# A two-layer transformer with routed experts on one core: the slots of cross-attention arranged anew

## The chip, the cores and the metric

The kernel runs on one NeuronCore of a Trainium2 chip. A core has five engines that run their own instruction streams and meet through semaphores: TensorE (PE, matrix products), VectorE (DVE), ScalarE (ACT), GpSimd (POOL) and SyncE (SP, which here only issues transfers). The metric is the device time of one execution in microseconds (us), the median of three runs. A profile is one further execution, recorded by the hardware profiler.

## The reference

Input x is 2 x 1024 tokens of width 256, and the context is 2 x 154 rows of width 256. All arithmetic is float32. Shortened to what is computed:

```python
def xattn(x, context, Wq, bq, Wk, bk, Wv, bv, Wo, bo, causal):   # 16 heads of depth 16
    q, k, v = x @ Wq.T + bq, context @ Wk.T + bk, context @ Wv.T + bv
    scores = einsum('bhtd,bhcd->bhtc', heads(q), heads(k)) / sqrt(16)
    if causal:                                  # layer 1: token t sees context rows 0..t
        scores = where(triu(ones(T, C), k=1), -inf, scores)
    return merge(einsum('bhtc,bhcd->bhtd', softmax(scores), heads(v))) @ Wo.T + bo

def ffn0(x):    # 9 experts of 704, the two best of sigmoid(x @ gate.T + bias), weights normalised
    return sum_e weight_e(x) * ((silu(x @ w1[e].T) * (x @ w3[e].T)) @ w2[e].T)

def ffn1(x):    # 8 experts of 1024, the two experts and their weights are inputs
    return sum_k w_k * (gelu(x @ u1[e_k]) @ u2[e_k]) + bias

x = x + xattn0(layernorm(x), context); x = x + ffn0(layernorm(x))
x = x + xattn1(layernorm(x), context, causal); x = x + ffn1(layernorm(x))
```

## The kernel before

The 2048 tokens are 16 tiles of 128; attention takes them two at a time, so a layer has 8 units of 256 tokens, 4 for each batch. The activations X stay in SBUF. After attention the tokens are written to DRAM sorted by expert (an indirect DMA, L511), the feed-forward part walks over tiles of sorted tokens (L954, L963), and layer 1 gathers its two results per token back (L494).

Attention is a loop over slots (L869). Slot k works at once on several units in different steps, and each engine has its own hand-written list of steps per slot; nothing reorders them afterwards. On TensorE slot k does the scores of unit k (16 matmuls, L745; DVE takes the peak of each, L1400, and two PSUM banks alternate), for unit k-1 the turned peaks and the scores once more in turned form (L777 to L784, followed by the exponentials on ACT, L1062), for unit k-2 the products with the values and the sums (`weigh`, L804) and the output projection (L814), for unit k-3 in layer 0 the second norm's transposes, gates and ranks for routing, and for unit k+1 the queries. ACT and DVE do the first norm of unit k+2 in the same slot.

A matmul here is float32 rounded to fp32r, so queries, keys and peaks are split into a high and a low part that are contracted together: 96 rows are high, high and low of two heads. The queries are made with tokens on partitions (L722, 4 matmuls per unit), DVE adds bias and scale (L1385), ACT writes the high part twice (L1037), POOL the low part (L500), and TensorE turns them with 16 transposes (`q_turned`, helper line L639), which ACT copies out in four pieces (L1046) into qT. Three qT buffers rotate.

`weigh(u, a)` handles four head pairs: 24 matmuls for values, sums and tails (the last 26 context rows), twice. ACT then makes 1/sum as exp(-ln) of each half (L1069, L1074), DVE normalises (L1420). The exponentials have one buffer of 10 x 512 columns, so the exponential of a unit waits until `weigh` has read the same columns of the unit before.

In layer 1 the units 0 and 4 have the causal mask. For their scores DVE adds it (L1397) before each peak; for the turned scores TensorE adds it with a matmul by the identity (L784).

Attention's buffers and the experts' second weight matrices share one arena in SBUF. What lies below attention's buffers may be loaded early: 7 of 9 experts in layer 0 (768 KB each, L366), 5 of 8 in layer 1 (1024 KB each). The other 2 and 3 are issued by SP once attention is done, in SP's queue ahead of the first sorted tile of tokens (L397). A queue's transfers of one engine are issued in program order.

## Time and profile before

| | us |
|---|---|
| median of 3 runs (1002.66 to 1002.74) | 1002.73 |
| the profiled execution | 1002.89 |
| its span, first to last instruction | 1001.4 |

| engine | busy us | share of the span | instructions |
|---|---|---|---|
| PE (matmul) | 869.9 | 87% | 6606 |
| PEld (weight load) | 729.2 | 73% | 6607 |
| DVE | 350.2 | 35% | 1013 |
| ACT | 366.3 | 37% | 748 |
| POOL | 235.4 | 24% | 298 |

The mean granted clock of TensorE is 0.918. The span divides at the first scores of a layer (41.2 and 607.8 us), at the end of layer 0's routing (231.4), at the end of attention of layer 1 (813.0) and at the first sorted tile's transposes of either feed-forward part (about 247 and 824.6). PE's matmuls are pipelined: the start of one to the start of the next is what it takes of the engine, and its own duration is longer. A bracket behind a row is the idle time before it and the instruction or transfer that ended it.

### The profile page before, as it was taken

To read this page: it belongs to the slowest core of one execution; us is meant where nothing else is said; L and a number is where in the kernel's file an instruction comes from. 1 tells how busy PE (TensorE), PEld (TensorE's weight loads), DVE (VectorE), ACT (ScalarE), POOL (GpSimd) and SP (SyncE) were. 2 spreads that over 40 slices of the span, in tenths; PEclk is the share of its full clock that TensorE was granted. 3 is DMA by queue.
4 is the path that set the end of the run, shared out by engine and by line. 5 is a ranking of instruction groups with operands and counts; after the bars stand their busy time and mean duration, and the time that the engine had idled before them with its cause. 6 is when DMAs were issued, how large, how long until landed. Compare 5 with 4: busy or idle time off the path is not lost. (4 is left out here: it accounts for less than half of the span.)

```text
span 1001.4 us, 18861 instructions
## 1 busy us (share of the span) xinstructions
PE 869.9 (87%) x6606; PEld 729.2 (73%) x6607; DVE 350.2 (35%) x1013; ACT 366.3 (37%) x748; POOL 235.4 (24%) x298
## 2 busy tenths in 40 slices
PE   6689999973999999999999872898888849999996
PEld 3367777652988899999999641676565629999995
DVE  5266676533311121222122153875755300000000
ACT  2467777641211112121212124476665612222220
POOL 3121133322033200000000342434424001323322
PEclk9589999995999999999999955599899969999999
DMA  7500001106567666656666121121100075666561
GB/s 250 226 1 1 2 27 38 41 25 226 210 205 206 205 222 233 226 204 217 237 225 242 63 102 63 63 86 43 41 24 23 6 304 165 195 166 202 163 199 22
DMA packets 36590, 135.20 MB, mean 135 GB/s; under 512 B 7984, under 2 KB 21296, under 8 KB 26800
## 3 DMA queue, kind: packets, MB, share of 16 engines
q1 hardware_dynamic: 26208, 115.58, 33.2%
q0 software_dynamic: 10320, 18.79, 7.2%
q8 instruction: 39, 0.64, 0.3%
q14 instruction: 23, 0.19, 0.1%
HBM read 115.45 MB, written 18.90 MB: 134 GB/s over the span
## 5 line engine op out<-in xcount | busy, mean ns | idle before, releaser
L954 PE MATMUL bank<-xtT,arena 128*128 128x128 f32 x2496 | 292.4, 277 | 0.0
L954 PEld LDWEIGHTS bank<-xtT,arena 128*128 128x128 f32 x2496 | 287.4, 194 | 0.1
L963 PE MATMUL bank<-arena,hidT 128*128 (+1 forms) x848 | 193.7, 379 | 1.5 <-DVE xy L1606 0.8
L963 PEld LDWEIGHTS bank<-arena,hidT 128*128 128x128 f32 x848 | 156.3, 190 | 20.9 <-issue 2.3
L745 PE MATMUL bank<-fast 96*128 96x308 f32 x256 | 95.0, 385 | 33.6 <-DVE nmax L1400 32.4
L1400 DVE TENSOR_REDUCE nmax<-bank 128x2 f32<-128x308 f32 x224 | 102.3, 470 | 58.2 <-PE bank L745 57.0
L1062 ACT ACTIVATE arena<-bank 128x512 f32<-128x512 f32 x160 | 90.4, 598 | 12.0 <-PE bank L777 6.7
L745 PEld LDWEIGHTS bank<-fast 96*128 96x128 f32 x256 | 51.0, 204 | 57.5 <-DVE nmax L1400 39.0
L1181 ACT COPY xtT<-bank 128x256 f32<-128x256 f32 x63 | 23.5, 372 | 182.2 <-PE bank L639 182.2
L588 POOL DMA_DIRECT2D ffn<-xy x40 | 22.0, 549 | 285.6 <-DVE xy L1603 285.6
L639 PE MATMUL bank<-ident,arena 128*96 128x128 f32 (+2 forms) x384 | 74.1, 307 | 15.0 <-ACT fast L1046 4.8
L1591 DVE TENSOR_TENSOR hidT<-arena,bank 128x512 f32<-128x512 f32 x40 | 27.5, 688 | 143.3 <-PE bank L954 143.3
L639 PEld LDWEIGHTS bank<-ident,arena 128*96 128x96 f32 (+2 forms) x384 | 49.0, 142 | 35.1 <-issue 17.1
L1606 DVE TENSOR_SCALAR xy<-bank,wt 128x256 f32<-128x256 f32 x23 | 11.1, 484 | 170.0 <-PE bank L963 170.0
L500 POOL TENSOR_TENSOR arena<-hidT,arena 128x256 fp32r<-128x256 f32 x32 | 23.3, 728 | 186.0 <-ACT arena L1037 186.0
L777 PE MATMUL bank<-fast 128*128 128x256 f32 x256 | 59.3, 311 | 3.5 <-ACT arena L1062 3.5
L804 PE MATMUL bank<-arena 128*32 128x256 f32 x768 | 51.3, 403 | 2.7 <-ACT arena L1062 2.7
L1046 ACT CAST fast<-bank 96x512 fp32r<-96x512 f32 x64 | 37.4, 584 | 40.1 <-PE bank L639 40.1
L639 PE MATMUL bank<-ident,xy 128*128 128x128 f32 x126 | 25.4, 285 | 29.6 <-DMA xy<-rows 29.6
L1198 ACT ACTIVATE hidT<-bank 128x512 f32<-128x512 f32 x46 | 27.5, 597 | 63.9 <-PE bank L954 63.9
L1190 ACT ACTIVATE arena<-bank 128x128 f32<-128x128 f32 x40 | 11.1, 278 | 100.7 <-PE bank L954 100.7
L616 POOL DMA_INDIRECT out<-xy,wt x23 | 36.8, 1601 | 46.3 <-DVE xy L1606 42.0
(194 smaller groups left out, 1036.3 us busy)
## 6 DMA issues: line engine op xcount, KB each, us to landing
arena<-in_w SPq DMA_DIRECT2D x40, 1408.0 KB, 6.1
arena<-in_u SPq DMA_DIRECT2D x31, 1024.0 KB, 4.9
xy<-rows SPq DMA_DIRECT2D x63, 128.0 KB, 4.9
arena<-in_w SPq DMA_DIRECT2D x9, 768.0 KB, 10.8
ffn<-xy POOLq DMA_DIRECT2D x40, 128.0 KB, 3.8
rows<-xtT SPq DMA_DIRECT2D x17, 128.0 KB, 4.7
pack<-in_pack SPq DMA_DIRECT2D x2, 1024.0 KB, 7.1
out<-X SPq DMA_DIRECT2D x2, 1024.0 KB, 10.9
```

The source lines that it names most:

```text
L616: g.indirect_dma_start(orows, bass.IndirectOffsetOnAxis(ap=wt[:, u, 1:2].bitcast(U32), axis=0), yt[:, u, :], None, compute_op=ALU.add).the ...
L639: return t.transpose(dst, src, ident[0:n, 0:n])
L745: t.matmul(bS[n % 2][:, 0:HP * C], qT[0:PK, U % 3, j, x * P:(x + 1) * P], kblk[0:PK, u // UB, j].rearrange("p h c -> p (h c)"), start=True ...
L777: i = t.matmul(dst, kblk[:, b, m, k, 0:P], qT[:, U % 3, m, :], start=True, stop=not more)
L804: m = t.matmul(bO[a][g * TC:(g + 1) * TC, half * UN:(half + 1) * UN], w, rows, start=k == 0, stop=k == HP)
L954: m = t.matmul(dst, w[:, k, n * P:(n + 1) * P], xtT[:, u, k, :], start=k == 0, stop=k == KC - 1)
L963: m = t.matmul(mY[:, 0:D], hidT[:, u, c * P:(c + 1) * P], arena[:, bass.ds(e * SW[L] + c * D, D)], start=c == 0, stop=c == nk - 1)
L1046: a.copy(qT[0:PK, U % 3, 4 * half:4 * half + 4, x * P:(x + 1) * P], bT[0:PK].rearrange("p (j n) -> p j n", j=4)).then_inc(s["qT_cp"], 1)
L1062: a.activation(probs[:, m], bE[(ME * U + m) % 2][:], ACT.Exp).then_inc(s["exped"], 1)
L1198: a.activation(hidT[:, u, j * 4 * P:(j + 1) * 4 * P], mG[3 * u + j][:], ACT.Gelu).then_inc(s["acted"], 1)
L1400: inc(v.tensor_reduce(nmax[:, x, HP * j:HP * (j + 1)], src, AX.X, ALU.max, negate=True), "maxed")
L1591: inc(v.tensor_tensor(hidT[:, u, 0:4 * P], acts[:, 0:4 * P], mG[3 * u + 1][:], ALU.mult), "hided")
```

## The change

- Queries are made turned at once: the weights are the stationary operand and the normed tokens move (4 matmuls), ACT adds bias and scale (`q_full`, two instructions), POOL writes the high part (`q_high`) and the low part (`q_low`), each 128x512. No transposes. The rows that the scores contract are brought into place by DMA: SP writes both parts into a DRAM tensor `queries` (two of 256 KB) and reads them into three groups of 32 rows of qT (three of 256 KB; high goes to two groups).
- The exponentials have two buffers. The early region shrinks by one buffer: 4 of 9 and 3 of 8 experts are loaded early.
- `weigh` works first on the sums of both halves, then on the values of both; the sums' logarithm, its exponential and the normalisation are one instruction each for both halves. Tails contract 64 rows instead of 128.
- The causal mask of the scores is added by TensorE, one more matmul per score in the masked units; the masks are built once, in layer 0.
- The scaling of both norms goes from ACT to POOL (one tensor_scalar per tile; the shift goes), and the two norms of a slot share their reciprocal roots. Routing of unit k-3 becomes unit k-4, and there is one slot more.
- Values of both batches and the second batch's turned keys are made in slot 0 instead of before it. The selection rows (`choosers`) are written in layer 0 only. Layer 1's gathered results have two buffers.

The constants, the transfers on SP, and the new steps (shortened):

```diff
-FIRST, LAST = -2, NU + 3
+FIRST, LAST = -2, NU + 4
-EARLY = [(SECOND - PT) // n for n in SW]
+EARLY = [(SECOND - 2 * PT) // n for n in SW]
...
+            def queries_in(L, u):
+                U = NU * L + u
+                sp.wait_ge(s["q_high"], U + 1)
+                if U >= 3:
+                    sp.wait_ge(s["st_mm"], ME * (U - 2))
+                for part in range(2):
+                    if part == 1:
+                        sp.wait_ge(s["q_low"], U + 1)
+                    sp.dma_start(qd[part].rearrange("(a p) n -> p a n", a=2), qhl[:, part]).then_inc(s[f"q_out{part}"], 16)
+                for part in range(2):
+                    sp.wait_ge(s[f"q_out{part}"], 16 * (U + 1))
+                    for row in ((0, TC), (2 * TC,))[part]:
+                        sp.dma_start(qT[row:row + TC, U % 3].bitcast(F32), qd[part].rearrange("(j r) n -> r j n", j=NS)
+                                     ).then_inc(s["qT_in"], 16)
...
+                def scale1(u):
+                    gp.wait_ge(s["rstds"], nth_norm(L, u - 2))
...
+                    for x in range(UT):
+                        g.tensor_scalar(xn[:, x], X[:, UT * u + x], mv[:, 0, x, 0:1], rstd[:, 0, x:x + 1], ALU.subtract, ALU.mult
+                                        ).then_inc(s["xn1"], 1)
...
+                def q_high(u):
+                    U = NU * L + u
+                    gp.wait_ge(s["qf_in"], 2 * U + 2)
+                    if U > 0:
+                        gp.wait_ge(s["qT_in"], QIN * U)
+                    g.tensor_copy(qhl[:, 0].bitcast(F32R), qf).then_inc(s["q_high"], 1)
+                def q_low(u):
+                    gp.wait_ge(s["q_high"], NU * L + u + 1)
+                    g.tensor_tensor(qhl[:, 1].bitcast(F32R), qf, qhl[:, 0], ALU.subtract).then_inc(s["q_low"], 1)
...
                 def scores(u, i):
-                    if j % 4 == 0:
-                        pe.wait_ge(s["qT_cp"], 2 * T + j // 4 + 1)
+                    if i == 0:
+                        pe.wait_ge(s["qT_in"], QIN * (U + 1))
...
+                    if more:
+                        o = P - x * P
+                        m = t.matmul(dst, identr, causal[:, o:o + C].unsqueeze(1).broadcast_to((P, HP, C)), start=False, stop=True)
...
+                def q_full(u):
+                    ac.wait_ge(s["q_mm"], U + 1)
+                    if U > 0:
+                        ac.wait_ge(s["q_low"], U)
+                    for a_ in range(2):
+                        a.activation(qf[:, a_], bT[:, a_ * UN:(a_ + 1) * UN], ACT.Identity, bias=bq[:, a_:a_ + 1], scale=SCALE
+                                     ).then_inc(s["qf_in"], 1)
```

The new list of TensorE's steps in a slot, from the second slot on:

```diff
+                        on(a, scores, 0)
+                        on(a, scores, 1)
+                        on(e, maxima_turned)
+                        on(n, norm_turned)
+                        on(p, weigh, 0)
+                        on(a, scores, 2)
+                        on(a, scores, 3)
+                        on(e, scores_turned, 0)
+                        on(n, queries)
...
+                        on(p, weigh, 1)
```

TensorE before, the first half of a steady slot of layer 0. L639 with bank4 turns normed tokens, then peaks; L745 are scores, L722 the queries, L804 `weigh`, L777 the turned scores:

```order
L639 MATMUL bank4<-ident,hidT 128x128 x4
L745 MATMUL bank0<-fast 128x308
L804 MATMUL bank5<-arena 32x256 x12
L804 MATMUL bank5<-arena,onm 32x256 x8
L804 MATMUL bank5<-arena,ont 32x256 x4
L745 MATMUL bank1<-fast 128x308
L639 MATMUL bank4<-ident,arena 128x128 x2
L745 MATMUL bank0<-fast 128x308
L722 MATMUL bank7<-pack,hidT 128x256 x2
L804 MATMUL bank6<-arena 32x256 x12
```

The same place after. L733 turns (with `last` the peaks, with `hidT` the tokens), L890 and L896 are `weigh`, L831 the scores, L866 the turned scores, L816 the queries:

```order
L733 MATMUL last<-ident,arena 128x128 x2
L733 MATMUL bank<-ident,hidT 128x128 x4
L890 MATMUL weighed<-arena,ont 32x256 x8
L896 MATMUL weighed<-arena,onm 32x256 x16
L831 MATMUL bank<-fast 128x308 x2
L866 MATMUL bank<-fast 128x256 x2
L816 MATMUL bank<-hidT,pack 128x256 x4
L831 MATMUL bank<-fast 128x308
```

The peaks are turned before the tokens, the sums stand alone ahead of the third score, and all four query matmuls stand together behind the first turned scores, with half of `weigh` ahead of them and half behind.

POOL before, one slot's round (L500 the low part of the queries, L511 the scatter of routed tokens, L485 the output bias):

```order
L500 TENSOR_TENSOR arena<-hidT,arena 128x16x16 x2
L511 DMA rows<-arena,idx 19584x256 x4
L485 TENSOR_TENSOR X<-X,pack 128x512
L500 TENSOR_TENSOR arena<-hidT,arena 128x16x16 x2
```

And after (L598 the scatter, L584 the high part, L588 the low part, L556 and L569 the scaling of first and second norm, L537 the output bias):

```order
L598 DMA rows<-arena,idx 19584x256 x4
L584 CAST arena<-hidT 128x512
L588 TENSOR_TENSOR arena<-hidT,arena 128x512
L556 TENSOR_SCALAR hidT<-X,mv,rstd 128x256 x2
L569 TENSOR_SCALAR arena<-X,mv,rstd 128x256 x2
```

POOL's round has five more vector instructions, and the scatter now stands ahead of the queries' parts.

## Rows read from the trace of the kernel before

**Rows 1.** Windows by stage: busy time (instructions) of each engine, granted clock, DMA.
```profile
core 0: us, PE busy (x) PEld busy (x) DVE busy (x) ACT busy (x) POOL busy (x), PEclk, DMA share, GB/s
41.20:231.40 190.20, 165.45 (x1496) 123.93 (x1494) 111.35 (x413) 129.67 (x251) 47.52 (x53) 0.94 0.06 22
231.40:247.10 15.70, 1.08 (x4) 0.74 (x5) 7.36 (x28) 0.37 (x1) 3.93 (x4) 0.50 0.74 251
563.90:607.80 43.90, 27.23 (x118) 15.23 (x118) 16.01 (x40) 14.78 (x27) 21.03 (x30) 0.63 0.23 75
607.80:813.00 205.20, 167.09 (x1402) 119.48 (x1402) 119.27 (x313) 114.85 (x221) 64.05 (x68) 0.87 0.17 55
813.00:824.60 11.60, 1.11 (x4) 0.74 (x5) 0.02 (x1) 0.37 (x1) 0.00 (x0) 0.50 0.99 389
```

**Rows 2.** Timeline of PE, a steady slot of layer 0 (start us, us): its two first rows.
```profile
96.31 1.50 PE L804 MATMUL bank<-arena 128*32 128x256 f32 x24
...
116.52 1.50 PE L804 MATMUL bank<-arena 128*32 128x256 f32 x24
```

**Rows 3.** Timeline of PE, a steady slot of layer 1.
```profile
676.26 1.50 PE L804 MATMUL bank<-arena 128*32 128x256 f32 x24
...
678.99 0.41 PE L745 MATMUL bank<-fast 96*128 96x308 f32 x1
...
679.61 1.03 PE L722 MATMUL bank<-pack,hidT 128*128 128x256 f32 x4
680.56 1.50 PE L804 MATMUL bank<-arena 128*32 128x256 f32 x24
...
690.48 0.60 PE L639 MATMUL bank<-ident,arena 128*96 128x128 f32 x4
690.83 0.48 PE L777 MATMUL bank<-fast 128*128 128x256 f32 x2
...
696.15 1.50 PE L804 MATMUL bank<-arena 128*32 128x256 f32 x24
```

**Rows 4.** Groups by line and shape: ACT and POOL (busy us, mean ns, idle before).
```profile
L1069 ACT ACTIVATE arena<-bank 128x256 f32<-128x256 f32 x32 | 12.1, 379 | 37.0 <-PE bank L804 36.9
L543 POOL CAST fast<-arena 128x256 fp32r<-128x256 f32 x1 | 0.4, 395 | 0.0
L500 POOL TENSOR_TENSOR arena<-hidT,arena 128x256 fp32r<-128x256 f32 x32 | 23.3, 728 | 186.0 <-ACT arena L1037 186.0
```

**Rows 5.** DMA issues: count, KB each, median us from issue to landing.
```profile
cT<-in_ctxt SPq DMA_DIRECT2D x1, 308.0 KB, 3.1
...
rows<-xtT SPq DMA_DIRECT2D x17, 128.0 KB, 4.7
```

**Rows 6.** Timeline of PE: two scores that waited for a peak in a masked slot.
```profile
703.31 0.62 PE L745 MATMUL bank<-fast 96*128 96x308 f32 x1 [4.36 <-DVE nmax L1400]
...
730.13 0.41 PE L745 MATMUL bank<-fast 96*128 96x308 f32 x1 [2.96 <-DVE nmax L1400]
```

**Rows 7.** Windows: the 3.5 us that follow each of these two waits.
```profile
703.30:706.80 3.50, 3.23 (x8) 2.07 (x8) 2.32 (x8) 1.86 (x5) 0.00 (x0) 0.50 0.02 5
730.10:733.60 3.50, 3.31 (x36) 2.15 (x40) 1.42 (x7) 2.31 (x7) 0.00 (x0) 1.00 0.00 0
```

**Rows 8.** Timeline of ACT, layer 1's prologue.
```profile
600.99 4.38 ACT L1111 CAST fast<-sel 32x2464 fp32r<-32x2464 f32 x2
```

**Rows 9.** Timeline of POOL and DVE: an addition and a difference beside it.
```profile
106.93 1.29 POOL L485 TENSOR_TENSOR X<-X,pack 128x512 f32<-128x512 f32 x1
...
107.04 1.21 DVE L1413 TENSOR_TENSOR arena<-nmax,arena 128x16 fp32r<-128x16 f32 x1
```

**Rows 10.** Around layer 0's first sorted tile: SP and PE timeline, then a window.
```profile
243.34 1.49 SPq L397 DMA_DIRECT2D xy<-rows  x2
...
245.47 0.66 PE L639 MATMUL bank<-ident,xy 128*128 128x128 f32 x2 [14.07 <-DMA xy<-rows]
...
236.00:241.00 5.00, 0.00 (x0) 0.00 (x0) 3.24 (x14) 0.00 (x0) 0.96 (x1) 0.50 0.97 368
```

More of the change, by code:

```diff
@@ L246, in program, with banks @@
         sel2 = pack[:, 1024:1024 + 2 * NT * E0]
-        bank = [ctx.enter_context(nc.psum_tensor(f"bank{i}", [P, 512], F32)) for i in range(8)]
+        def banks(name, n):
+            t = ctx.enter_context(nc.psum_tensor(name, [P, n * 512], F32))
+            return [t[:, i * 512:(i + 1) * 512] for i in range(n)], t
+        low_banks, _ = banks("bank", 5)
+        weighed, both_halves = banks("weighed", 2)
+        bank = low_banks + weighed + banks("last", 1)[0]
         bS = bank[0:2]
@@ L301, in routed, with norms, nth_norm @@
         def routed(L, u):
-            return L == 0 or u is not None and u < UB
+            return u is not None and (L == 0 or u < UB)
+        def norms(L, k):
+            g = unit_at(k, 3)
+            return unit_at(k, -2), g if routed(L, g) else None
+        def nth_norm(L, k):
+            return sum(any(u is not None for u in norms(l, j)) for l in range(L + 1)
+                       for j in range(FIRST, LAST if l < L else k + 1))
         def expert_tiles(eng, L, step):
@@ L413, in ffn @@
                 expert_tiles(sp, L, step)
+            def queries_in(L, u):
[12 more added lines that the diff above has]
+                                     ).then_inc(s["qT_in"], 16)
+            for u in range(NU):
+                queries_in(0, u)
             sp.wait_ge(s["cnt_mm"], 1)
@@ L421, in _ @@
             sp.dma_start(pack[:, PACK1:PACK], pack1[:, PACK1:PACK]).then_inc(s["packed2"], 16)
-            for e in range(EARLY[1]):
-                sp.wait_ge(s["gathered"], 64 * (e + 1))
-                experts(1, e, e + 1)
+            for u in range(NU):
+                if u < EARLY[1]:
+                    sp.wait_ge(s["combined"], UT * (u + 1))
+                    experts(1, u, u + 1)
+                queries_in(1, u)
             ffn(1)
@@ new lines, in scale2 @@
+                def scale2(u):
+                    U = NU * L + u
+                    gp.wait_ge(s["rstds"], nth_norm(L, u + 3))
+                    if U >= 2:
+                        gp.wait_ge(s[f"scattered{U % 2}"], 64 * (U // 2))
+                        gp.wait_ge(s["x2T_mm"], min(U - 1, NU))
+                    if U == 0:
+                        gp.wait_ge(s["masks"], MASKS)
+                    for x in range(UT):
+                        g.tensor_scalar(xn2[:, U % 2, x], X[:, UT * u + x], mv[:, 1, x, 0:1], rstd[:, 1, x:x + 1], ALU.subtract, ALU.mult
+                                        ).then_inc(s["xn2s"], 1)
@@ L580, in attention @@
                         add_bo(f)
-                    if L == 1 and unit_at(k, -3) is not None:
-                        gather(k + 3)
+                    if L == 1 and routed(L, r):
+                        add_fb(r)
             def ffn0():
@@ new lines, in exponent, with sums_ln @@
+                    if u == 1 and m == 0:
+                        ac.wait_ge(s["v_cp"], 4 * (L + 1) * NB)
+                    a.activation(probs[:, u % 2, m], bE[(ME * U + m) % 2][:], ACT.Exp).then_inc(s["exped"], 1)
+                def sums_ln(u):
+                    U = NU * L + u
+                    ac.wait_ge(s["pv_mm"], U + 1)
+                    if U > 0:
+                        ac.wait_ge(s["oT_in"], U)
+                    a.activation(recs, bOs[:, :, 1], ACT.Ln).then_inc(s["ln_s"], 1)
@@ L1167, in attention @@
-                    on(e, exponent, 9)
-                    if p is not None and routed(L, p):
-                        scale2(p)
+                    if k == 0:
+                        xnT_out(1)
+                        if L == 0:
+                            choosers(0)
+                        q_full(1)
+                        rstd_of(k)
+                        if L == 0:
+                            choosers(1)
+                            ac.wait_ge(s["masks"], 6)
+                            for i in range(P // TC):
+                                a.copy(maskT[i * TC:(i + 1) * TC], early_masks[1][0:TC]).then_inc(s["masks"], 1)
+                    else:
+                        on(n, xnT_out)
+                        on(e, m_out)
+                        on(e, exponent, 0)
+                        on(n, q_full)
+                        on(e, exponent, 1)
+                        on(r, x2T_out)
+                        on(e, exponent, 2)
+                        on(k, rstd_of)
+                        on(p, sums_ln)
+                        on(p, sums_out)
+                        on(e, exponent, 3)
+                        on(e, exponent, 4)
+                        on(e, exponent, 5)
+                        on(e, exponent, 6)
+                        on(e, exponent, 7)
+                        on(e, exponent, 8)
+                        on(e, exponent, 9)
```

755 lines of the change are left out of this document (353 added, 402 removed).

## The prediction

> **What bounds the kernel now.** I read the windows by stage first [rows 1]. They divide the profiled execution's span of 1001.4 us, which lies 1.5 us below that execution's time of 1002.89; the median is 0.16 lower still. The change touches attention: layer 0's slots with their routing (190.2 us), the wait for the first sorted tile (15.7), layer 1's prologue (43.9), its slots (205.2) and the second such wait (11.6), together 466.6 us, and the 41.2 us ahead of the first score. The other 493.6 us, the two feed-forward parts, run the same code, and I leave them as they are.
>
> The timeline of TensorE comes next. A steady slot lasts from one `weigh` to the next: 116.52 - 96.31 = 20.2 us in layer 0 [rows 2], and 696.15 - 676.26 = 19.9 us in layer 1 [rows 3]. In both, PE is at work nearly all the time, so PE's list is the bound and what leaves it shortens the slot. In layer 1's slots as a whole PE is busy 167.1 of 205.2 us with a mean clock of 0.87 [rows 1]: the missing time lies in the first slots and in the masked ones, where a score waited 4.36 and 2.96 us for a peak [rows 6].
>
> **PE's list.** What goes are 16 transposes in four groups. A group takes 690.83 - 690.48 = 0.35 us of the engine [rows 3], so 4 x 0.35 = 1.4 us per slot. The queries keep four matmuls of the same shape, and `weigh` keeps its 96 narrow ones (48 of them from 676.26 to 678.99, 2.73 us; 5.5 for all). With the second norm's work one slot later, a routed slot of layer 0 becomes 20.2 - 1.4 = 18.8. In layer 1 and in the unrouted slots of layer 0 the waits on peaks and exponentials, about 1.4 us, should mostly go too, since the exponentials no longer wait for `weigh`; I keep 0.3 of them: 19.9 - 1.4 - 1.1 = 17.4. Eleven of the 14 slots that make queries after the first (k = 0 to 6 in each layer) are of this kind, three are routed.
>
> **The new chain.** The queries for unit k+1 are now begun and needed within one slot: this loop has to close before the next slot's first score. From the slot's start: two scores, the peaks turned, the tokens turned (about 1.2 us together, twice the 0.62 from 678.99 to 679.61, which holds a score, a turn and a score), half of `weigh` (2.7), two more scores and a turned score (0.7), the queries (twice 680.56 - 679.61, 1.9) [rows 3]: 6.5. Two ACT instructions of 256 columns from PSUM, 0.38 each [rows 4]: 7.2. The high part on POOL, twice the 0.395 us of a 256-column cast: 8.0. The low part, 1.29 by the addition of the same shape [rows 9] or 2 x 0.728 [rows 4], leaves 9.3 to 9.5. Then a transfer out and one back, which this kernel has never done. From below, a transfer takes 3.1 us, as 308 KB did, from above 4.7, as 128 KB did in a queue of 17 [rows 5]. The second trip begins 1.3 later and the third read of 256 KB lies behind two others (0.7 us at the 368 GB/s of [rows 10]). So the queries land after 8.0 + 1.3 + 2 x 3.1 = 15.5, or at most 8.0 + 1.3 + 2 x 4.7 + 0.7 = 19.4. I take the lower price with the 0.7, since 308 KB is the row nearer in size: 16.2. That lies inside 17.4, so the round trip is covered, by 1.2 us only. If it isn't, every microsecond beyond is paid 11 times, and beyond 18.8 14 times.
>
> The Trainium skill, "DMA: Bandwidth & Descriptors", section "Anatomy of one DMA — SWDGE (gpsimd) path", gives a transfer a fixed 2.0 us and its bytes at 436 GB/s. An estimate by that page is 2.6 us for 256 KB, and the queries would land at 14.5 plus the third read. The trace agrees for 308 KB (2.7 against 3.1) and not for the 128 KB writes (2.3 against 4.7) [rows 5]; by that page the rival of the long trip would fall, by the second row it stands.
>
> **Other edits inside the slots.** POOL's round becomes high, low, four scalings at 0.73 and the addition: 0.8 + 1.3 + 2.9 + 1.3 = 6.3 us, beginning at 7.2 and ending near 13.6; scatters or gathers of the next round come after it and before the next queries. Hidden by PE. ACT loses four scalings, two casts and four copies and gains two instructions. The mask is 16 matmuls of the kind of a score, about 0.26 each: 4.2 us more of PE in each masked slot, a quarter of the 1.03 of four query products [rows 3], against additions of DVE that held scores for up to 4.36 [rows 6]. One DMA set per slot on SP comes behind expert loads in three slots of layer 1 (1 MB, 2.7 us each at [rows 10]); some of that shows.
>
> **The sum by stages**, against [rows 1].
> - Layer 0, prologue and slots. The first score waits for a round trip now (about 9 us), but loses the selection rows (the pair took 4.38 in layer 1 [rows 8]) and three projections: 42 instead of 41.2. Slots: 20 (values, second keys inside), 17.5, 2 x 17.4, 3 x 18.8, then 16, 13.5, 12 and 13 for the last two as the pipeline empties: 183.2. End of routing at 225.2: -6.2. Only a small gain, because one slot more is run and the first slot is longer.
> - First wait. Three more experts, 2.36 MB, lie ahead of the first tile. Before, the tile was asked for at 243.34 and used at 245.47 with the loads all but through; at 368 GB/s the loads need 6.4 us more, of which 2 to 3 were slack [rows 10]: +3.
> - Layer 1's prologue: selection rows (4.38 [rows 8]), fills and second keys go, the round trip comes: 37.6, -6.3.
> - Layer 1's slots: 20 + 17.4 + 5 x 17.4 + 4.2 for the mask + 14 + 13.5 + 12.5 = 168.6: -36.6. Most of the gain is here, because the masked slots lose the waits on DVE and the first one its late start.
> - Second wait: two experts more, 2.1 MB at the 389 GB/s of that stage, with nothing to hide it: +5.4.
>
> -6.2 + 3 - 6.3 - 36.6 + 5.4 = -40.7 on the profiled execution: 1002.89 - 40.7 = 962. **I predict 961.**
>
> **The rivals.**
> - *VectorE is held by GpSimd.* A difference of 16 columns on DVE took 1.21 us beside an addition on POOL and ended with it [rows 9]. POOL has 5 us more per slot. If one such hold of 1.3 us falls on the peaks' path to the next slot's turn in each of 14 slots: +18, 979. Against it: POOL's work ends near 13.6, the last peaks come at 17. The Trainium skill, "GPSIMD Engine Reference", section "Specifications", says the two share their SBUF interfaces and contend when DVE reads two SBUF inputs; the row agrees.
> - *The trip is long, PE stays warm.* Landing at 19.4: 11 x 2.0 + 3 x 0.6 = +24, 985. For it: the 4.7 row, and 1 KB pieces; against it the 3.1 row.
> - *The trip is so long that the clock falls: slower.* After a wait of 4.36 us the granted clock was 0.50 for 3.5 us, after 2.96 it was 1.00 [rows 6, 7]. If the queries land past 21.4, PE idles 4 us at each slot's start, runs the first products at 1.2 of 2.4 GHz, and the chain itself begins some 2.5 us later: slots of 23.9. That is 11 x 6.5 + 3 x 5.1 = +87, about 1048. Even warm, the kernel stops being faster when the slots grow by 41 / 14 = 2.9 us, so when the trip from the high part's end exceeds some 12.3 us, against 8.2 in my sum.
> - *The emptying slots are shorter.* I gave six of them 12 to 16 us, most of it guessed for waits between engines; with `weigh` at 5.5 us [rows 3] and about as much for the rest of PE's list they could take 11 or so, 2.5 off each, and the mask's 2 in slot 4 may hide: -17, 944.
> - *The gain is spent*: round trips and loads eat just what PE saves, 1002.
>
> **How the numbers follow.** My forecast 0.50 (own range 949 to 974); shorter, near 944, 0.15; DVE held 0.12; long and warm 0.12; spent 0.02; clock fallen 0.09. The range holds the first four: 938 to 990. A change within 0.2% (2 us) can't be told from none by a measurement of this kernel. Faster 0.89, the same 0.02, slower 0.09.
>
> **What the next profile would show.** Right: slots 17 to 18 us in layer 1 and near 19 in layer 0; the first score of a slot waits under 1 us for the queries' rows; a transfer to `queries` takes about 3 us and the reads the same; clock 1.00 in steady slots; the masked slot 4 near 21.6; the first sorted tile 3 and 5 us later in its stage. Wrong: a wait of several us of the first score on the reads, with or without a granted clock of 0.50 behind it; differences on DVE of over 1 us on the path to the turned peaks; a stage outside attention that changes by more than 2 us.

## The result, and the profile after

The changed kernel takes 988.38 us (median of 4 runs, 986.41 to 990.40), the one before beside it 1002.74: a ratio of 0.9851, interval 0.9826 to 0.9876. Forecast were 961 us and a range of 938 to 990. The direction was right and the size a third: 14.4 us instead of 41.7. The profiled execution (987.18 us, span 985.7) is 15.7 us shorter than the one before. Its windows by stage, cut at the events of [rows 1] (the last one runs 0.6 us beyond its event, the first expert matmul at 808.41), and behind them two slots of layer 0 and one of layer 1:

```profile
core 0: us, PE busy (x) PEld busy (x) DVE busy (x) ACT busy (x) POOL busy (x), PEclk, DMA share, GB/s
41.33:244.84 203.51, 170.99 (x1438) 120.22 (x1438) 109.23 (x387) 96.42 (x172) 83.82 (x80) 0.87 0.22 64
244.84:264.30 19.46, 1.11 (x4) 0.77 (x5) 7.36 (x28) 0.37 (x1) 3.94 (x4) 0.50 0.96 371
581.58:620.03 38.45, 13.54 (x44) 7.75 (x45) 10.52 (x24) 4.95 (x15) 23.09 (x24) 0.64 0.37 111
620.03:790.95 170.92, 154.77 (x1380) 108.87 (x1380) 98.45 (x259) 84.29 (x149) 90.23 (x88) 0.93 0.36 109
790.95:809.00 18.05, 1.73 (x7) 1.37 (x8) 0.00 (x0) 0.72 (x2) 0.17 (x1) 0.58 1.01 396
97.77:114.86 17.09, 16.54 (x158) 11.55 (x158) 10.56 (x32) 10.49 (x19) 7.95 (x7) 1.00 0.29 79
114.86:137.45 22.59, 19.39 (x175) 14.48 (x175) 13.95 (x49) 11.09 (x20) 8.47 (x8) 0.92 0.23 59
675.92:693.04 17.12, 16.69 (x160) 11.75 (x161) 12.16 (x36) 10.50 (x19) 10.25 (x10) 1.00 0.36 97
```

| stage | before | forecast | after |
|---|---|---|---|
| first score of layer 0 | 41.2 | 42 | 41.3 |
| layer 0's slots and routing | 190.2 | 183.2 | 203.5 |
| wait for the first sorted tile | 15.7 | 18.7 | 19.5 |
| layer 1's prologue | 43.9 | 37.6 | 38.5 |
| layer 1's slots | 205.2 | 168.6 | 170.9 |
| second wait | 11.6 | 17.0 | 17.5 |

Layer 1 as a whole did what was forecast, but partly by cancelling: its plain slots 2 and 3 are 17.0 and 17.1 us where 17.4 was forecast, the masked slot 4 is 18.8 instead of 21.6, and slots 5 and 6 are 19.1 and 18.8 instead of 17.4. A plain slot without routing is 17.1 us in both layers, with the granted clock at 1.00. Most of the error, 20.3 of 25 us, lies in one row: layer 0's slots became 13.3 us longer instead of 7 shorter. Cut at the turning of the peaks, its slots 0 to 3 took 19.6, 17.2, 19.7 and 17.1 (forecast 72.3 together, measured 73.5), the routed slots 4 to 6 took 22.6, 21.3 and 20.0 (forecast 56.4, measured 63.9), slots 7 to 9 17.6, 16.9 and 12.9 (41.5, measured 47.4), the last two 18.7 (13).

The timeline of TensorE in slot 4, the rows that begin it, that waited, the gates (L926), and the row that begins the next:

```profile
114.86 0.44 PE L733 MATMUL last<-ident,arena 128*128 128x128 f32 x2
...
121.70 0.63 PE L733 MATMUL bank<-ident,arena 128*128 128x128 f32 x4 [0.54 <-ACT hidT L1143]
...
125.58 0.95 PE L926 MATMUL last<-gw,hidT 128*128 128x9 f32 x8
...
128.18 1.10 PE L907 MATMUL last<-pack,arena 128*128 128x256 f32 x4 [0.78 <-DVE z L1505]
...
131.48 2.06 PE L907 MATMUL last<-pack,arena 128*128 128x256 f32 x4 [1.67 <-DVE X L1486]
...
137.45 0.44 PE L733 MATMUL last<-ident,arena 128*128 128x128 f32 x2
```

Three waits, 3.0 us, all at or behind the routing's steps. The second norm's turned tokens share a PSUM bank with the queries, and wait 0.54 until ACT has read these (L1143). The output projections (L907) share a bank with the gates, and the program lets the first wait until VectorE has read the gates (z). The second waits for the residual of the first (X), and VectorE's list, with GpSimd's addition in between, shows why it is late:

```profile
127.88 0.16 DVE L1505 TENSOR_TENSOR z<-last,gb 128x18 f32<-128x18 f32 x1
...
128.78 1.28 POOL L537 TENSOR_TENSOR X<-X,pack 128x512 f32<-128x512 f32 x1
...
128.88 1.20 DVE L1517 COPY mxs<-mx 128x4 f32<-128x4 f32 x1
...
130.63 0.44 DVE L1544 TENSOR_TENSOR cum<-cum,both 128x9 f32<-128x9 f32 x2
131.01 0.42 DVE L1486 TENSOR_TENSOR X<-X,last 128x256 f32<-128x256 f32 x1
```

The whole choice of experts stands between z and the residual. A copy of 4 columns in it took 1.20 us beside GpSimd's addition; in slot 6, with no addition, it took 0.15, and the second output waited 0.70 instead of 1.67. The slot that the forecast was worked out from has no such waits. There the two output projections began 2.1 and 4.2 us behind the gates, with other products between, two groups of the transposes among them; in the new slot 4 only 1.8 and 3.5 us of work lie there. VectorE's list had the residuals ahead of the counting of experts, too. Slot 3 before:

```profile
105.66 1.03 PE L833 MATMUL bank<-gw,hidT 128*128 128x9 f32 x8
...
107.76 1.03 PE L814 MATMUL bank<-pack,arena 128*128 128x256 f32 x4
...
109.88 1.13 PE L814 MATMUL bank<-pack,arena 128*128 128x256 f32 x4
```

At the end of routing the last unit's tokens come late. GpSimd's and TensorE's timelines:

```profile
228.30 1.06 POOL L598 DMA_INDIRECT rows<-arena,idx  x1 [6.35 <-DVE idx L1563]
...
234.73 2.43 POOL L569 TENSOR_SCALAR arena<-X,mv,rstd 128x256 f32<-128x256 f32 x2 [1.56 <-issue]
...
237.22 1.12 PE L733 MATMUL bank<-ident,arena 128*128 128x128 f32 x4 [4.02 <-POOL arena L569]
```

The reciprocal roots of this unit were there at 229.0. Its scaling (L569) stands behind four scatters of an older unit (the first at 228.30) whose buffer it takes over.

DMA issues of the new tensor, median us to landing, which answer to [rows 5]; then SP and TensorE at the start:

```profile
fast<-queries SPq DMA_DIRECT2D x48, 256.0 KB, 3.9
queries<-arena SPq DMA_DIRECT2D x32, 256.0 KB, 2.1
```

```profile
24.68 1.72 SPq L453 DMA_DIRECT2D queries<-arena  x2
35.98 1.31 SPq L457 DMA_DIRECT2D fast<-queries  x3
...
41.33 0.85 PE L831 MATMUL bank<-fast 96*128 96x308 f32 x2 [17.51 <-DMA fast<-queries]
```

In the slots the trip is 2.1 + 3.9. Later first scores hardly wait, but for that of slot 2 in each layer (2.19 and 1.49 us), behind a slot 1 that has no `weigh` yet. The first trip takes 16.7 us, since SP had queued 3.1 MB of expert weights ahead of it.

### The profile page after: what moved, and what is told of

The parts are those of the page before. It is cut to its first block and busy times, and to the rows that moved or that the text cites. A ratio compares the mean times of both kernels' runs of the same rounds, so it can differ in the third digit from the quotient of the medians.

```text
span 985.7 us, 18146 instructions
## 1 busy us (share of the span) xinstructions
PE 834.0 (85%) x6382; PEld 698.5 (71%) x6383; DVE 314.7 (32%) x905; ACT 290.0 (29%) x582; POOL 309.5 (31%) x354
## 3 DMA queue, kind: packets, MB, share of 16 engines
q1 hardware_dynamic: 47968, 136.29, 41.7%
## 5 line engine op out<-in xcount | busy, mean ns | idle before, releaser
L1062 PE MATMUL bank<-xtT,arena 128*128 128x128 f32 x2256 | 265.2, 277 | 0.0
L1062 PEld LDWEIGHTS bank<-xtT,arena 128*128 128x128 f32 x2256 | 260.2, 194 | 0.1
L1071 PE MATMUL last<-arena,hidT 128*128 (+1 forms) x848 | 193.7, 379 | 1.5 <-DVE xy L1683 0.8
L1071 PEld LDWEIGHTS last<-arena,hidT 128*128 128x128 f32 x848 | 156.3, 190 | 20.9 <-issue 2.3
L831 PE MATMUL bank<-fast 96*128 96x308 f32 x256 | 95.6, 396 | 38.1 <-DMA fast<-queries 21.2
L831 PEld LDWEIGHTS bank<-fast 96*128 96x128 f32 x256 | 49.7, 203 | 64.4 <-issue 42.6
L1255 ACT COPY xtT<-weighed 128x256 f32<-128x256 f32 x63 | 23.5, 372 | 191.7 <-PE weighed L733 191.6
L866 PE MATMUL bank<-fast 128*128 128x256 f32 x256 | 57.3, 300 | 5.3 <-ACT arena L1162 2.9
L733 PE MATMUL weighed<-ident,xy 128*128 128x128 f32 x126 | 25.4, 285 | 39.5 <-DMA xy<-rows 39.0
L702 POOL DMA_DIRECT2D wt<-wrows x23 | 13.3, 579 | 134.8 <-issue 134.8
L866 PEld LDWEIGHTS bank<-fast 128*128 128x128 f32 x256 | 43.9, 196 | 11.7 <-ACT arena L1162 5.6
L733 PEld LDWEIGHTS weighed<-ident,xy 128*128 128x128 f32 x126 | 17.3, 145 | 47.8 <-issue 32.9
L716 POOL DMA_INDIRECT out<-xy,wt x23 | 36.6, 1592 | 45.7 <-DVE xy L1683 39.4
L907 PE MATMUL last<-pack,arena 128*128 128x256 f32 x128 | 37.4, 415 | 14.1 <-DVE X L1486 7.3
L598 POOL DMA_INDIRECT rows<-arena,idx x32 | 31.8, 994 | 51.9 <-DVE idx L1563 44.4
L556 POOL TENSOR_SCALAR hidT<-X,mv,rstd 128x256 f32<-128x256 f32 x32 | 39.5, 1239 | 8.2 <-ACT rstd L1127 8.2
```

The source lines that it names most:

```text
L556: g.tensor_scalar(xn[:, x], X[:, UT * u + x], mv[:, 0, x, 0:1], rstd[:, 0, x:x + 1], ALU.subtract, ALU.mult).then_inc(s["xn1"], 1)
L598: g.indirect_dma_start(xs[L], bass.IndirectOffsetOnAxis(ap=at.bitcast(U32), axis=0), xn2[:, U % 2, x, :], None).then_inc(s[f"scattered{U % ...
L716: g.indirect_dma_start(orows, bass.IndirectOffsetOnAxis(ap=wt[:, u, 1:2].bitcast(U32), axis=0), yt[:, u, :], None, compute_op=ALU.add).the ...
L733: return t.transpose(dst, src, ident[0:n, 0:n])
L831: m = t.matmul(dst, qT[0:PK, U % 3, j, x * P:(x + 1) * P], kblk[0:PK, u // UB, j].rearrange("p h c -> p (h c)"), start=True, stop=not more)
L866: i = t.matmul(dst, kblk[:, b, m, k, 0:P], qT[:, U % 3, m, :], start=True, stop=not more)
```

## The experiments

The theory after the trace: layer 0's routing holds TensorE (bank, VectorE's list, GpSimd's order). Rivals: the round trip takes what PE saves, or GpSimd's slower scaling makes the end long. Kernels are the changed one with the edit shown (shortened), timed against the kernel before on the same chip, which took 1001.4 to 1004.4 us there, so ratios compare better than medians. The changed kernel itself, run again, has a ratio of 0.9844 (0.9795 to 0.9894). The intervals of the residual, the third buffer, tiles before experts and the mask overlap with that, so what these edits do is read from their slots and not from their medians.

**Residual first on VectorE.**

```diff
                         on(r, where)
+                        on(p, residual, 0)
+                        on(a, peak, 10)
                         on(r, number)
                         on(r, choose)
+                        on(a, peak, 11)
+                        on(p, residual, 1)
                         on(r, count)
                         on(r, add_up, 0)
                         on(r, add_up, 1)
-                        on(p, residual, 0)
-                        on(a, peak, 10)
-                        on(a, peak, 11)
-                        on(p, residual, 1)
```

> Edit: VectorE adds each projected tile to the residual before it goes on with the routing steps of the same slot (the residual of tile 0 ahead of the experts' numbers, of tile 1 ahead of the counts); nothing else. My theory on the missing gain is that layer 0's routed slots are held by VectorE's order: the second output projection waited 1.67 us in slots 4 and 5 and 0.70 in slots 6 and 7 for a residual that stands behind the whole routing chain, and the ranks wait behind that. It expects these waits to go, 1 to 1.7 us in each of slots 4 to 8, so the stage from the first score to the end of routing (203.5 us) falls by 4 to 8 us and the time to about 982. The rival, that the round trip of the queries takes what PE saves, expects another wait in the same slots, on the queries' rows, and 988 again.

Measured: 981.13 us, ratio 0.9788 (0.9749 to 0.9826). TensorE in slot 4:

```profile
125.20 1.10 PE L907 MATMUL last<-pack,arena 128*128 128x256 f32 x4 [0.78 <-DVE z L1505]
...
127.48 1.13 PE L907 MATMUL last<-pack,arena 128*128 128x256 f32 x4 [0.65 <-DVE X L1486]
...
129.69 0.40 PE L935 MATMUL last<-both,ustrict 128*128 128x18 f32 x2 [0.56 <-DVE cum L1544]
```

The 1.67 fell to 0.65, and the ranks (L935) wait 0.56 instead: slots 4 to 6 are 20.8, 20.8 and 19.8. Against 21.3, 21.3 and 20.0, which the unedited slots take at full clock (in the run with the queries first), that is 0.2 to 0.5 each, not 1 to 1.7. The end, from slot 8 on, was 48.3 us, not shorter than the 46.7 to 47.9 without the edit. So this order alone is little; the rest of the lower time comes from slots at a higher clock and a first feed-forward part 2.7 shorter, which the edit doesn't touch. One reason stands in VectorE's list of slot 4. In this order the residual still comes behind the held copy:

```profile
125.91 1.20 DVE L1517 COPY mxs<-mx 128x4 f32<-128x4 f32 x1
127.02 0.41 DVE L1486 TENSOR_TENSOR X<-X,last 128x256 f32<-128x256 f32 x1
```

**A bank of its own for gates and ranks.**

```diff
-                            m = t.matmul(bD[:, x * E0:(x + 1) * E0], x2T[:, k, x * P:(x + 1) * P], gw[:, k, :],
+                            m = t.matmul(bT[:, x * E0:(x + 1) * E0], x2T[:, k, x * P:(x + 1) * P], gw[:, k, :],
...
-                    dst = bD[:, 0:UT * E0]
+                    dst = bT[:, 0:UT * E0]
```

> Edit: gates and ranks of layer 0 use the PSUM bank of the turned tokens instead of the bank that turned peaks and output projections share; nothing else. In the changed kernel's slots 4 to 8 the first output projection waited 0.5 to 1.3 us (3.9 in all) for VectorE to read the gates out of that bank. Theory: a shared bank orders work that has no data in common; it expects these waits to go: -2.5 to -4, 984 where the changed kernel has about 988, the second output's wait of 1.67 stays. Rival, VectorE's list is the limit and the first output would only be followed by a longer wait of the second: 0 to -1, 987.

Measured: 978.15 us, ratio 0.9734 (0.9714 to 0.9755). Slot 4:

```profile
126.02 1.13 PE L907 MATMUL last<-pack,arena 128*128 128x256 f32 x4 [0.22 <-DVE arena L1480]
...
129.87 1.13 PE L907 MATMUL last<-pack,arena 128*128 128x256 f32 x4 [2.20 <-DVE X L1486]
```

The wait on z is gone, and the second output waits 2.20 instead of 1.67: the rival's picture. Slots 4 to 6 are 21.0, 21.0 and 19.7, 0.3 less each. The end, from slot 8 on, is 43.7 us instead of 46.7 to 47.9. That makes some 4 us, as the theory expected, but most of it at the end; the rest of the 10 us that the median fell by is not traced to the edit.

**A third buffer for the second norm, scaling ahead of the scatter.**

```diff
-        xn2 = upper(2 * UT * D).rearrange("p (u x d) -> p u x d", u=2, x=UT)
+        xn2 = upper(3 * UT * D).rearrange("p (u x d) -> p u x d", u=3, x=UT)
...
-                    if L == 0 and unit_at(k, 5) is not None:
-                        scatter(k - 5)
...
                         scale2(g_)
+                    if L == 0 and unit_at(k, 5) is not None:
+                        scatter(k - 5)
```

> Edit: three buffers for the second norm's tokens instead of two, and in layer 0 GpSimd scales the next unit before it issues the scatter of an older one. Theory: layer 0's last unit pays for the order on GpSimd: its scaling stood behind four scatters and their landing, PE waited 4.0 us for it. It expects the last transposes 5 to 6 us earlier, the end of routing 5 to 7 us earlier, and a time of about 982, or 985 if the scatters, which now all come late, hold the first sorted tile. The rival, that the slower scaling itself (1.22 us a tile on GpSimd against 0.54 on ScalarE before) makes the tail long, expects 1 to 2 us at most: 987.

Measured: 982.33 us, ratio 0.9808 (0.9774 to 0.9842). The last unit, GpSimd and then TensorE:

```profile
224.62 2.44 POOL L568 TENSOR_SCALAR arena<-X,mv,rstd 128x256 f32<-128x256 f32 x2 [3.97 <-ACT rstd L1126]
227.23 1.04 POOL L597 DMA_INDIRECT rows<-arena,idx  x1 [0.17 <-POOL arena L568]
...
228.63 1.09 PE L732 MATMUL bank<-ident,arena 128*128 128x128 f32 x4
```

The scaling takes 2.44 us as before but begins with its reciprocal roots, and TensorE no longer waits. From slot 8 to the end of routing 42.1 us instead of 46.7 to 47.9: 4.6 to 5.8, as expected of the order. The scaling's own time isn't what made the end long. Part of it is paid back: slots 5 and 6 are 21.7 and 21.4 instead of 21.3 and 20.0. GpSimd's addition in slot 5 now holds another instruction of VectorE (L1562, 1.83 us, ending with the addition), a score waits 1.72 for its peak, and the granted clock behind that wait is 0.55.

**The first queries ahead of the experts.**

```diff
-            experts(0, 0, EARLY[0])
...
                 queries_in(0, u)
+                if u == 0:
+                    experts(0, 0, EARLY[0])
```

> Edit: SP issues the four early experts of layer 0 after the first unit's queries instead of before. In the changed kernel the first transfer of queries was issued at 24.7 us and its reads only at 36.0, behind 3.1 MB of expert weights, and PE waited 17.5 us. Theory: it is this queue and not the transfers' own time: out and back then take 2.1 and 3.9 us as later in the slots, the first score comes at 31 to 33 us instead of 41.3, and the time falls by 7 to 10 to about 980. Rival (the round trip is slow by itself at the start): first score at 39 or later, 987. A second rival: the colder start or the experts' weights beside the second unit's round trip give 3 to 5 us back: 984.

Measured: 973.95 us, ratio 0.9744 (0.9691 to 0.9796). Here the first score came at 32.91 us, 8.4 earlier, as expected; the rest of the difference of 14 is slots at a higher clock (layer 0's add up to 6 less than in the first profile), and what is left isn't traced.

**Tiles before experts.**

```diff
-                experts(L, EARLY[L], EXP[L])
                 if L == 0:
+                    experts(0, EARLY[0], EARLY[0] + 2)
...
                         first_weights(i + 1, 1 - u)
+                    if isinstance(i, int) and i == 0:
+                        if L == 1:
+                            sp.dma_start(out[:, 0:TB, :], X[:, 0:TB, :]).then_inc(s["stored"], 16)
...
+                        experts(L, EARLY[L] + 2 * (L == 0), EXP[L])
```

> Edit: at the start of both feed-forward parts SP asks for the sorted tiles first. In layer 0 two experts are still loaded ahead of the first tile and three after the second tile; in layer 1 all five, and the two stores of the output, come after the second tile. The smaller early region cost 3.8 us at the first start (19.5 against 15.7) and 5 to 6 at the second. It expects layer 0's first transposes 3 to 4 us earlier, layer 1's main work 10 to 15 us earlier (it then waits neither for 5 MB of experts nor for 2 MB of stores), and about 974. If the later loads collide with the tiles that follow, or the results wait for the stores, half of it is given back: 981.

Measured: 988.64 us, ratio 0.9886 (0.9828 to 0.9943), nothing gained. Layer 1's first tiles came at 786.2 instead of 802.8, and then:

```profile
809.76 0.69 PE L734 MATMUL weighed<-ident,xy 128*128 128x128 f32 x2 [18.55 <-DMA xy<-rows]
```

The third tile, which TensorE turns before it computes with the second, stood behind 7 MB. So the same with one expert per tile:

```diff
+                        e = EARLY[L] + 2 * (L == 0) + i - 1
+                        if i >= 1 and e < EXP[L]:
+                            experts(L, e, e + 1)
```

> Edit: tiles first as in the run before it, but the experts left over are issued one per token tile (layer 0: two at the start, then one each with tiles 1 to 3; layer 1: one each with tiles 1 to 5), and the two stores of the output with tiles 0 and 1. In the run before, the third tile of layer 1 stood behind 7 MB and PE waited 18.6 us for it. Theory: the price of the smaller early region is only the place in the queue: layer 0's first tile 3 to 4 us earlier than in the changed kernel, layer 1's steady tiles from about 797 instead of 809, in all -10 to -14, near 975 (the changed kernel's runs lie between 986 and 990). Rival, that the bytes must be paid anyway while the weights of the first tiles compete with them: waits of the same sum appear in the first five tiles, -3 at most, 985.

Measured: 975.43 us, ratio 0.9711 (0.9693 to 0.9730), -12 as expected, but all of it in layer 1: its first tiles come at 790.02 and the third at 798.68, where the changed kernel had 802.83, 807.93 and 813.12. Layer 0's first tile came 3.5 us earlier after the end of routing, and the way from there to layer 1's first score took 4.4 longer. The smaller early region thus cost layer 1 a place in a queue, and layer 0 nothing that this order gives back. Why layer 0's feed-forward part grew is open: with three experts loaded at once it took only 0.8 longer in the run before.

**The mask back on VectorE.**

```diff
-                    dst, more = bS[n % 2][:, 0:HP * C], masked_unit(L, u)
+                    dst, more = bS[n % 2][:, 0:HP * C], False
...
+                    if masked_unit(L, u):
...
+                        step_on(v.tensor_tensor(msc[:, n % 2], src, causal[...], ALU.add), "masked", counts)
+                        src = msc[:, n % 2]
                     inc(v.tensor_reduce(nmax[:, x, HP * j:HP * (j + 1)], src, AX.X, ALU.max, negate=True), "maxed")
```

> Edit: one part of the change undone: the causal mask of the scores is added by VectorE before each peak again (layer 1, units 0 and 4), not by TensorE. Theory on where the gain of layer 1 came from: before, its masked slot 4 lasted 28.2 us against 19.9 of a steady one, now 18.8 against 17.1, so TensorE's mask costs 1.7 and saves some 6.6 of the 36 us. Expected here: slot 4 between 24 and 27, slot 0 longer by 4 to 8, time +10 to +14: 1000. Rival (the longer masked slots of before came from the transposes and the single buffer of exponentials): slot 4 stays within 2 us of 18.8, time 988 to 991.

Measured: 996.25 us, ratio 0.9898 (0.9851 to 0.9944). TensorE, the turned peaks that begin slots 4 and 5 of layer 1:

```profile
697.84 0.44 PE L734 MATMUL last<-ident,arena 128*128 128x128 f32 x2
...
720.85 0.47 PE L734 MATMUL last<-ident,arena 128*128 128x128 f32 x2
```

Slot 4 is 23.0 us instead of 18.8, slot 0 25.9 instead of 21.5, together 8.6. The median is 8.4 above the changed kernel's 987.88 below, which by itself would not be clear of the noise. The mask's place is worth some 8 of layer 1's 34 us, less than the 10 to 14 expected. No run takes the other 26 apart.

**One more hop in the queries' trip.**

```diff
+                    sp.dma_start(qd2[part], qd[part]).then_inc(s[f"q_hop{part}"], 16)
+                for part in range(2):
+                    sp.wait_ge(s[f"q_hop{part}"], 16 * (U + 1))
```

> Edit: the changed kernel with one more hop in the queries' round trip: each part is copied in DRAM to a second tensor before it is read back (256 KB each). It tests the step that the trip of about 8 us is covered in a steady slot, by some 1.2 us. Expected if it is, and if a hop costs the 2 to 3 us that the first one does (2.1 out): steady slots of layer 1 and unrouted ones of layer 0 grow from 17.1 by 1 to 2, each first score then waiting for the queries' rows, routed slots hardly; +12 to +20, about 1004. If the trip had been far from the end (cover of 4 us or more), 988 as without the hop. If the wait at each slot's start reaches some 4 us and the clock falls: slots of 22 and more, above 1040.

Measured: 1023.62 us, ratio 1.0211 (1.0178 to 1.0243). The hop takes 3.0 us. A slot of layer 0, TensorE and the window of its first 4 us:

```profile
104.99 0.55 PE L835 MATMUL bank<-fast 96*128 96x308 f32 x2 [2.03 <-DMA fast<-queries]
...
106.97 3.32 PE L900 MATMUL weighed<-arena,onm 128*32 128x256 f32 x32
```

```profile
104.50:108.50 4.00, 3.51 (x40) 1.94 (x44) 2.59 (x10) 2.24 (x3) 0.00 (x0) 0.74 0.01 4
```

Layer 0's unrouted slots 2 and 3 are 20.6 and 20.5 instead of 17.1, with a wait of 2.0 and 2.5 on the queries: a cover of 0.5 to 1 us (up to 0.4 more, as the reads took 4.3 here), near the 1.2 of the forecast. Routed slots 5 and 6 don't change. The time grew by 36 us, between the 12 to 20 that were expected and the case of the fallen clock: these slots grow by 3.4, because after this wait the granted clock drops and the first half of `weigh` takes 3.32 us instead of 1.93. The slower case of the prediction is real, as the ratio above 1 shows, and begins at a shorter wait than the 4 us that it assumed.

**The changed kernel again.**

> No edit: the changed kernel once more, on the chip of these runs. Its first four runs spread from 986.4 to 990.4 where the kernel before spread little, and its profiled slots 2 and 4 had a granted clock under 1. Expected if the spread is the clock falling in some executions at the waits of the routed slots: 980 to 990, with another set of slots at the longer of two lengths (about 17.1 or 19.7 unrouted, 21.3 or 22.7 routed) in its profile. If the slots' lengths are fixed by the order alone: the same lengths as in its first profile, 988.

Measured: 987.88 us (981.52 to 991.47), ratio 0.9844 (0.9795 to 0.9894). Its profile has 21.3 in slot 4 where the first had 22.6, and 18.6 in slot 2 where that had 19.7. Slot 2, from turned peaks to turned peaks:

```profile
77.46 0.57 PE L733 MATMUL last<-ident,arena 128*128 128x128 f32 x2
96.05 0.44 PE L733 MATMUL last<-ident,arena 128*128 128x128 f32 x2
```

**All together.** The first queries first, the third buffer, gates and ranks in the other bank with the residual ahead of the choice of experts, tiles before experts:

```diff
                         on(a, peak, 9)
+                        on(p, residual, 0)
+                        on(a, peak, 10)
                         on(r, where)
                         on(r, number)
                         on(r, choose)
+                        on(a, peak, 11)
+                        on(p, residual, 1)
                         on(r, count)
```

> Edit: all of it together: the first queries ahead of the experts on SP, three buffers for the second norm with scaling ahead of the scatter, gates and ranks in the turned tokens' bank, residual before the choice of experts on VectorE, tiles ahead of the remaining experts. If the pieces are separate terms: -9 (start) -5.5 (end of routing) -5 (routed slots) -11 (two feed-forward starts) from about 987: 957. If they cover one another (a later start of the feed-forward part waits for scatters or tables anyway, or the routed slots are held by POOL and VectorE whichever order): 965.

Measured: 960.72 us (953.99 to 963.38), ratio 0.9554 (0.9518 to 0.9590). Slots 4 to 6 are 19.8, 20.8 and 19.5; in slot 5 GpSimd's addition, now behind the scatter, held a cast of VectorE for 1.12 us at the slot's end. With the addition ahead of the scatter and layer 0's last experts loaded at once:

> Edit: the combination of before with two places mended that its trace showed: layer 0's three last experts are issued at once after the second tile (one per tile had made the feed-forward part itself 3 to 4 us longer), and GpSimd adds the output bias ahead of the scatter (in the combination its addition came at the slot's end and held a cast of VectorE there for 1.1 us, PE waited 0.96). Expected if both are as told: 960.7 - 3 - 1 to 2 = 955 to 957. If the longer feed-forward part was chance or the hold only moves to another instruction: 960.

Measured: 960.30 us (957.86 to 961.69), ratio 0.9567 (0.9541 to 0.9593): the same time. Slot 5 fell to 19.9; layer 0's feed-forward part stayed long, so the single loads were not what made it so. Slot 4, TensorE's waits, then the copy of VectorE:

```profile
113.44 0.63 PE L738 MATMUL bank<-ident,arena 128*128 128x128 f32 x4 [0.55 <-ACT hidT L1148]
...
119.36 1.13 PE L912 MATMUL last<-pack,arena 128*128 128x256 f32 x4 [0.22 <-DVE arena L1485]
...
123.45 0.40 PE L940 MATMUL bank<-both,ustrict 128*128 128x18 f32 x2 [0.48 <-DVE cum L1549]
...
121.54 0.28 DVE L1522 COPY mxs<-mx 128x4 f32<-128x4 f32 x1
```

Without its waits of 1.25 this slot is 18.6 us, TensorE's own list. Here the residual stands ahead of the copy, and the copy takes 0.28 instead of 1.20. That fits what list and bank give in slot 4, 1.5 us together and only 0.5 and 0.3 alone: the new order also takes the hold away. In slot 6, where no addition holds VectorE, the single gains simply add up (0.2 and 0.3 alone, 0.6 together). No run has this order without the other edits; the third buffer alone and the first queries alone leave slot 4 at 21.3. Layer 0's slots and routing take 190.9 us (34.55 to 225.48, where the last product begins; cut so, the changed kernel's first profile has 202.9). Both combinations are 4.3 to 4.5% faster than the kernel before, and some 28 us faster than the changed one.

## Why the prediction was wrong

- "PE's list is the bound and what leaves it shortens the slot": right where nothing is routed. 17.1 instead of 17.4 in both layers; layer 1's slots fell by 34.3 of the 36.6 forecast, its prologue by 5.4 of 6.3, and the waits before the sorted tiles grew by 3.8 and 5.9, as 3 and 5.4 were forecast. No run parts the 1.4 for the transposes from the 1.1 for the waits, and the mask came out by luck: its slot was 2.8 cheaper than forecast, the two slots behind it 3.1 dearer together.
- The step that failed is "a routed slot of layer 0 becomes 20.2 - 1.4 = 18.8". I subtracted from a slot before in which TensorE doesn't wait on routing, and took the new list to have no such waits either. At full clock slots 4 to 6 took 21.3, 21.3 and 20.0. Slot 4 has 3.0 us of waits: 0.5 on the bank shared with the queries, 0.8 on the bank shared with the gates, and 1.7 on the residual behind the choice of experts, of which some 1.0 is the copy held by GpSimd. Less these waits the list itself is 18.3, and 18.6 in the last combination, so PE's list was costed well and is not the bound there. The slot falls to 19.8 once bank, list and hold are mended together (in a run with other edits too); bank or list alone gives 0.2 to 0.5.
- The same step one term on: "13 for the last two". I wrote that the slower POOL round was hidden by PE; at the end no scores cover it, and scaling behind scatters costs 4.6 to 5.8 us there. I counted POOL's busy time and not what waits behind it.
- Sized wrong: four scalings at 0.73, the price of a difference; a tensor_scalar on GpSimd took 1.22. (POOL's round has four more vector instructions than before, not five.) Its busy time is hidden in the slots, as said. The sum gives 962, and no term stands for the step to 961.
- "VectorE is held by GpSimd" was a rival at 0.12 and happens, but inside the routed slots, 1.05 us in slots 4 and 5, and not at the turn of each slot. At a turn it is seen once, in layer 1, where the difference L1473 took 1.93 us, ending with an addition of GpSimd:

```profile
749.71 0.69 PE L733 MATMUL last<-ident,arena 128*128 128x128 f32 x2 [1.76 <-DVE arena L1473]
```

- The round trip: 2.1 out and 3.9 back against 3.1 and 3.8 assumed, covered by 0.5 to 1 in the slots that have `weigh`. Here the forecast held, also for the first score, though by cancelling, so by luck: the trip took 16.7 instead of about 9, and what else stands before was done by 25 us. The Trainium skill, "DMA: Bandwidth & Descriptors", section "Anatomy of one DMA — SWDGE (gpsimd) path", has 2.0 us and the bytes at 436 GB/s for a transfer that GpSimd issues. An estimate by that page is 2.6 us for each of these, which SyncE issued; the trace's 2.1 and 3.9 lie on both sides of it.
- The clock: I let it fall after 4 us of idle only, because of [rows 6, 7]. Slot 2 shows that it can fall after about 2. The first score of the slot and the window after it, in the changed kernel and in the run with the queries first:

```profile
77.41 0.88 PE L831 MATMUL bank<-fast 96*128 96x308 f32 x2 [2.19 <-DMA fast<-queries]
...
78.09:82.00 3.91, 3.91 (x39) 2.08 (x41) 1.72 (x6) 2.37 (x3) 0.00 (x0) 0.50 0.01 4
```

```profile
68.17 0.56 PE L831 MATMUL bank<-fast 96*128 96x308 f32 x2 [2.12 <-DMA fast<-queries]
...
68.56:72.50 3.94, 3.94 (x61) 2.43 (x60) 2.02 (x7) 2.50 (x3) 0.00 (x0) 1.00 0.02 4
```

The same wait within 0.07 us, 0.50 in one and 1.00 in the other: 19.7 us against 17.0 for the slot. The wait can be shorter still. Slot 8 begins behind a wait of 0.99 us in both profiles of the changed kernel; the 2.7 us that follow, in the first and in the second:

```profile
196.30:199.00 2.70, 2.70 (x30) 1.07 (x34) 0.82 (x4) 1.92 (x2) 2.09 (x3) 0.52 0.27 102
193.29:196.00 2.71, 2.71 (x50) 1.32 (x50) 0.83 (x4) 1.91 (x2) 2.10 (x3) 1.00 0.26 101
```

In the first profile this is 2.7 us of slot 2, 1.3 of slot 4 and 1.2 of the end.

Of the 20.3 us missing in layer 0, the clock accounts for 5.2 (2.7 + 1.3 + 1.2), the order on GpSimd for 4.6, and bank, list and hold for 4.0 (slots 4 to 7 at full clock: 80.2 us, in the last combination 76.2). The other 6.5 are what no edit took away: waits that the last combination still has in its slots of 19.8, 19.9 and 19.5 (forecast 18.8), slot 7 with 17.0 instead of 16, and an end of 42.1 to 43 instead of 38.5, less 1.5 that the first four slots, at full clock, took under their forecast. The division isn't unique: with the bank alone the end fell by 3.0 as well. What sets the clock's fall between two equal waits stays open, and with it part of the differences between single runs: the changed kernel's eight lie between 981.5 and 991.5.

## What to carry to other kernels

When a list is rewritten, cost each slot kind by the new list's own waits: who reads the bank that the next product writes, and what stands before that reader on its engine. When an edit takes away less than the wait it aimed at, look at what the moved instruction still stands behind: here it was another engine's hold. At the end of a pipeline, where no other work covers a queue, follow what waits behind each engine's long instructions; and put a transfer that is needed now ahead of those that are needed later, but not all of the later ones ahead of the next small one.

## What the runs showed of the hardware

Not expected: a copy of 128x4 on VectorE took 1.20 us beside GpSimd's 128x512 addition and 0.15 alone, with one operand to read. The hold moves with the order: a tensor_scalar (L1562) took 1.83, to the addition's end, in the run with the third buffer. A tensor_scalar of 128x256 on GpSimd takes 1.22 us, a difference 0.73. 256 KB take 2.1 us from SBUF to DRAM, 3.0 from DRAM to DRAM and 3.9 from DRAM into 32 rows, three in one queue. TensorE's granted clock was 0.50 after a wait of 2.19 us in one execution and 1.00 after 2.12 in another, and 0.52 and 1.00 after the same wait of 0.99 in two executions of one kernel.
